# Q for 256 tokens at a time, two chunks to a bank, with half the lead

## The chip, the cores and the metric

The kernel runs on one Trainium2 chip, on all 8 NeuronCores, in one launch. Every core gets one of the 8 batch entries (4096 tokens of 1024 channels) and its own copy of the weights; the cores exchange nothing. The metric is the device time in microseconds of the slowest core.

## The reference

One layer: a linear attention with an exponential feature map, and behind it a linear layer with block-quantised operands, each with a layer norm ahead of it and a residual around it.

```python
def attn(x, W_qkv, W_proj, b_proj):          # 16 heads of 64
    q, k, v = split(x @ W_qkv.T)
    q = exp(-0.5 * q ** 2); k = exp(-0.5 * k ** 2)
    kv = einsum('bhnd,bhne->bhde', k, v)      # sum over all 4096 tokens
    z = 1.0 / (einsum('bhnd,bhd->bhn', q, k.sum(axis=2)) + 1e-06)
    out = einsum('bhnd,bhde,bhn->bhne', q, kv, z)
    return out @ W_proj.T + b_proj
def ffn(x, weight, bias):                     # blocks of 32 along the inputs
    # rows of x and of weight: scale = max|block| / 7.5, values rounded to fp6 (e2m3)
    return dequant(x) @ dequant(weight).T + bias
x = x + attn(layernorm(x)); x = x + ffn(layernorm(x))
```

## The kernel before

A core's 4096 tokens are 32 tiles of 128. Each engine has its own hand-written program; semaphores with counts order them. There is no planner: the order in which an engine's program calls its functions is the order of its work.

**Stage 1 (to about 291 us)** goes once over all tiles: load, layer norm, transposes into `lnT` (which holds all normalised tokens, channels on the partitions), K and V matmuls (`kv_group`, line 263), squares and exponentials of K on ScalarE, and the sum over tokens of K times V in three PSUM banks (`kv_acc`, line 271). The FFN weight is quantised on the way.

**The prologue** follows. K times V, block-diagonal, is transposed and multiplied into the projection weight, 16 `merge` matmuls (line 301) whose results VectorE (line 513) and ScalarE (line 646) copy by turns to `wk_sb`. Normalising the rows of `out` and projecting them then becomes one matmul with this merged weight. Biases are loaded when stage 1 ends; GpSimd adds the first to four tiles of `x` at once (line 691).

**Stage 2** goes once more over the tiles. Q is made in chunks, `q_chunk(i)`: 128 of the 1024 output channels for 512 tokens, so 8 chunks for a super tile of 4 tiles and 64 in all; 8 matmuls of 512 columns (line 284) fill one of the banks `mm[0]` and `mm[1]`. For every chunk ScalarE takes the square out of the bank (line 588) and the exponential into a slot of `qs` (line 592), a ring of 16 slots of 512 columns in the former V weights. `den(i)` (line 293) multiplies the slot by the block-diagonal sums of K, `z_exp(i)` (lines 596 and 600) makes 1/z of it by a logarithm and an exponential on ScalarE, and `normalise_q(i)` (line 509) multiplies the slot by it on VectorE.

Iteration n of the main loop has, on TensorE: chunks 2n + 8 and 2n + 9, the first half of `proj(n)` (line 316), a `den`, the transposes of tile n - 2, the second half of `proj(n)`, the other `den`, and `ffn(n - 2)` (line 326, 16 matmuls). VectorE has the quantisation of tile n - 1 (lines 452 to 460), `residual1(n)` (line 521), the statistics of the second layer norm (lines 526 to 531), both `normalise_q` and `residual2(n - 2)` (line 537). ScalarE has two `q_exp`, the copy of the transposes (line 570), two `z_exp` and the second layer norm (lines 605 to 613). GpSimd adds the biases (lines 691 and 695); the second waits until this iteration's two `normalise_q` are over. SyncE stores a finished tile and loads the tile 8 later.

Ten chunks are thus made ahead of the second iteration, eight ahead of the loop and two in iteration 0, and iterations 28 to 33 have none. Of the waits, `q_chunk(i)` waits for the square of chunk i - 2, `den(i)` for the exponential of chunk i and the logarithm of chunk i - 1, and `proj(n, 0)` for the normalised chunks of its super tile, if n is the first tile of it.

Of the kernel before, what the change touches and what calls it, by code (L numbers as in the profile page):

```python
# [16 lines left out]
NTOK = 4096  # L17
# [5 lines left out]
def build_nc():  # L23
# [19 lines left out]
    wv = sbt("wv_sb", [128, 8 * D], BF16)  # L43
# [130 lines left out]
        return vt[:, 2048 + (i % 2) * 512:2048 + (i % 2 + 1) * 512]  # L174

    def qs(i):
        return wv[:, (i % 16) * 512:(i % 16 + 1) * 512]

    def lnT_tile(c, n):
        return lnT[:, c * NTOK + n * 128:c * NTOK + (n + 1) * 128]  # L180
# [1 line left out]
    def w_cols(w, c, o, width=512):  # L182
        return w[:, c * D + o:c * D + o + width]
# [60 lines left out]
    def tensor_program(e):  # L244
# [22 lines left out]
        def kv_acc(n):  # L267
# [6 lines left out]
                             stop=(n == NT - 1 and c in (2, 5, 7)), skip_group_check=True)  # L274
            m.then_inc(kvm, 1)

        def q_chunk(i):
            st, c8 = divmod(i, 8)
            if i >= 2:
                e.wait_ge(qsq, i - 1)  # L280
            else:
                e.wait_ge(ksq, 2 * NT - 1 + i)
            for c in range(8):
                m = e.matmul(mm[i % 2], w_cols(wq, c, 128 * c8, 128),  # L284
                             lnT[:, c * NTOK + st * 512:c * NTOK + (st + 1) * 512],
                             start=(c == 0), stop=(c == 7))
            m.then_inc(qmm, 1)

        def den(i):
            e.wait_ge(qex, i + 1)  # L290
            if i >= 1:
                e.wait_ge(zln, i)
            e.matmul(kvp[2], ksbd[:, 128 * (i % 8):128 * (i % 8 + 1)], qs(i),  # L293
                     start=True, stop=True).then_inc(dmm, 1)

        def merge(i):
            c, h = i // 2, i % 2
# [4 lines left out]
                     start=True, stop=True).then_inc(mcm, 1)  # L302

        def proj(n, g):
            st = n // 4
            if n > 0:
                if g == 0:
                    e.wait_ge(rs1, n)
            elif g == 0:
                e.wait_ge(mcv, 8)  # L310
            else:
                e.wait_ge(mca, 8)
            for c in range(8):
                if n % 4 == 0 and g == 0:
                    e.wait_ge(qzc, 8 * st + c + 1)
                m = e.matmul(mm[2 + g], qs(8 * st + c)[:, (n % 4) * 128:(n % 4 + 1) * 128],  # L316
                             w_half(wk, c, g), start=(c == 0), stop=(c == 7))
            m.then_inc(mmm, 1)

# [49 lines left out]
        kv_acc(NT - 1)  # L369
        q_chunk(2)  # L370
        q_chunk(3)
        q_chunk(4)
        e.wait_ge(kvd, 1)
        transposes(kvbd, ("kv", 0))
        q_chunk(5)
        e.wait_ge(ksd, 1)
        e.wait_ge(wp_s, 16)
        e.wait_ge(tev, use_no[("kv", 0)] + 1)
        for i in range(16):
            if i % 4 == 0:  # L380
                den(i // 4)
            merge(i)
        q_chunk(6)
        den(4)
        q_chunk(7)
        den(5)

        for n in range(NT + 2):  # L390
            i = 2 * n + 8
            if i < 64:
                q_chunk(i)
                if n == 0:
                    den(6)
                q_chunk(i + 1)
                if n == 0:
                    den(7)
            if n < NT:
                proj(n, 0)  # L400
            if i < 64:
                den(i)
            if n >= 2:
                e.wait_ge(xq, n - 1)
                transposes(xds(n - 2), ("q", n - 2))
            if n < NT:
                proj(n, 1)
            if i < 64:
                den(i + 1)
            if n >= 2:  # L410
                ffn(n - 2, 0)
                ffn(n - 2, 1)

    def vector_program(e):
# [121 lines left out]
            e.wait_ge(fmm, 2 * n + 2)  # L536
            e.tensor_tensor(x, ffp[:], x, ALU.add).then_inc(rs2, 1)  # L537

        for i in range(4, 6):
            normalise_q(i)  # L540
        for n in range(NT + 2):
            i = 2 * n + 8
            if n == 0:
                normalise_q(6)
                normalise_q(7)
            if 1 <= n <= NT:
                e.wait_ge(nr2, n)
                if n >= 3:
                    e.wait_ge(ttr, use_no[("q", n - 3)] + 1)
                quant(l2s(n - 1), xds(n - 1), xq)  # L550
            if n < NT:
                residual1(n)
                stats2(n)
            if i < 64:
                normalise_q(i)
                normalise_q(i + 1)
            if n >= 2:
                residual2(n - 2)

    def scalar_program(e):  # L560
# [25 lines left out]
        def q_exp(i):  # L586
            e.wait_ge(qmm, i + 1)
            e.activation(sqs(i), mm[i % 2], AF.Square).then_inc(qsq, 1)  # L588
            e.drain()  # L589
            if i % 8 == 0 and i >= 16:  # L590
                e.wait_ge(mmm, i - 8)
            e.activation(qs(i), sqs(i), AF.Exp, scale=-0.5).then_inc(qex, 1)

        def z_exp(i):
# [42 lines left out]
            q_exp(i)  # L637
        evict(("kv", 0), kvT.rearrange("p (c i) -> p c i", c=8))
        q_exp(4)
        q_exp(5)  # L640
        for i in range(16):
            if i % 4 == 0:
                z_exp(i // 4)
            if i % 2 == 1:
                e.wait_ge(mcm, i + 1)
                e.activation(w_half(wk, i // 2, 1), (mm[3] if i % 4 == 1 else kvp[1]), AF.Copy,
                             bias=0.0).then_inc(mca, 1)
        q_exp(6)
        z_exp(4)
        q_exp(7)  # L650
        z_exp(5)
        for n in range(NT + 2):
            i = 2 * n + 8
            if i < 64:
                q_exp(i)
                if n == 0:
                    z_exp(6)
                q_exp(i + 1)
                if n == 0:
                    z_exp(7)  # L660
            if n >= 2:
                if n >= 4:
                    e.wait_ge(fmm, 2 * (n - 3))
                evict(("q", n - 2), xdT(n - 2).rearrange("p (c i) -> p c i", c=8))
            if i < 64:
                z_exp(i)
                z_exp(i + 1)
            if n < NT:
                norm2(n)

    def gpsimd_program(e):
        e.iota(ident[:].bitcast(I16), [[-1, 128]], base=0, channel_multiplier=1,
               allow_small_or_imprecise_dtypes=True).then_inc(iot, 1)

        def load_half(dst, src, h, done):
            e.dma_start(out=dst[:, 4096 * h:4096 * (h + 1)], in_=src[:, h, :]).then_inc(done, 16)

        e.wait_ge(xld[2], 16)  # L680
        load_half(wk, wk_d, 0, wk_s[0])
        load_half(wk, wk_d, 1, wk_s[1])
        load_half(wv, wv_d, 0, wv_s[0])
        load_half(wv, wv_d, 1, wv_s[1])
        e.wait_ge(nrm, 12)
        e.dma_start(out=wq[:].rearrange("p (c o) -> p c o", c=8), in_=wq_d[:, :, :]).then_inc(wq_s, 16)
        e.dma_start(out=wpv.rearrange("p (c o) -> p c o", c=8), in_=wp_d[:, :, :]).then_inc(wp_s, 16)

        def add_bp(n):
            e.wait_ge(xld[n % 8], x_loaded(n))  # L690
            e.tensor_tensor(xs2(n), xs2(n), bp_bc, ALU.add).then_inc(xb, 1)  # L691

        def add_bf(n):
            e.wait_ge(nr2, n + 1)
            e.tensor_tensor(xs2(n), xs2(n), bf_bc, ALU.add).then_inc(xf, 1)  # L695

        e.wait_ge(bia, 32)
        for n in range(3):
            add_bp(n)

        for n in range(NT + 1):
            if n + 3 < NT:
                if n >= 1:
                    e.wait_ge(xq, n)
                add_bp(n + 3)
            if n >= 1:
                e.wait_ge(qzc, min(2 * n + 10, 64))
                if n < NT:
                    e.wait_ge(st2, n + 1)
                add_bf(n - 1)  # L710
# [46 lines left out]
```

## Time and profile before

| | |
|---|---|
| median of 3 runs | 701.09 us (699.2 to 703.57) |
| the profiled execution | 702.65 us |
| its span on the slowest core, core 3 | 701.1 us |
| spans of the other cores | 690.7 to 697.3 us |
| mean granted clock of TensorE | 0.988 to 0.992 |
| TensorE busy | 637.5 us, 3480 matmuls |
| VectorE busy | 447.4 us |
| ScalarE busy | 384.4 us |
| GpSimd busy | 155.3 us |

All rows below are of core 3 in this one execution, unless they name another core. The start of an instruction is counted from the core's first one. Times of matmuls in groups overlap: a matmul is shown from its start until its last result, while the next already runs, so the pace is read from one group's start to the next one's.

### The profile page before, as it was taken

The page shows a single profiled execution, that of the slowest core. Times are in us where ns is not written, and L with a number is a line of the kernel's source. Part 1 is how long each engine was busy: PE and PEld are TensorE (multiplying, and loading weights), DVE is VectorE, ACT ScalarE, POOL GpSimd, SP SyncE. Part 2 cuts the span into 40 slices and gives each one's busy share as a digit, 9 for nine tenths or more (in the row PEclk, how much of TensorE's full clock was granted, in tenths as well). Part 3 has the DMA queues.
Part 4 walks back from the last instruction along what each step waited for, and adds up shares of the span by engine and source line. Part 5 has one row for each costly group of instructions (what it writes and reads, how often), then busy time and mean ns, then how long its engine had stood idle before and what let it go on. Part 6 is the DMA issues. An engine that isn't in the chain of part 4 may idle for free.

```text
span 701.1 us, 11098 instructions; the slowest of 8 cores (690.7 to 701.1 us)
## 1 busy us (share of the span) xinstructions
PE 637.5 (91%) x3480; PEld 305.8 (44%) x3480; DVE 447.4 (64%) x681; ACT 384.4 (55%) x658; POOL 155.3 (22%) x75
## 2 busy tenths in 40 slices
PE   1699999889999999978799999999999999999756
PEld 1245545445445445433344444444444444444322
DVE  5133464654665665353777777787877777778774
ACT  3333444354444445487767667676666666765321
POOL 1000000000000000050444444444444434443321
PEclk9999999999999999999999999999999999999997
DMA  6990109923302321012022222222222231311102
GB/s 167 190 242 32 61 1 203 182 97 121 122 27 94 132 81 61 24 68 90 1 90 91 91 91 90 91 93 89 96 85 102 80 115 66 121 61 60 61 35 86
DMA packets 16185, 64.68 MB, mean 92 GB/s; under 512 B 1792, under 2 KB 1792, under 8 KB 15360
## 3 DMA queue, kind: packets, MB, share of 16 engines
q1 hardware_dynamic: 15264, 55.58, 22.5%
q0 software_dynamic: 864, 8.39, 7.6%
q8 instruction: 30, 0.49, 0.3%
q14 instruction: 27, 0.22, 0.1%
HBM read 55.57 MB, written 16.78 MB: 103 GB/s over the span
## 4 chain that ended last, share of the span: by engine, by line
PE 70%; DMA 11%; DVE 7%; DVEq 3%; ACT 3%; issue 3%; ACTq 3%; POOL 0%; SPq 0%; POOLq 0%
PE ffp L326 14%; PE mm L284 14%; PE att L316 13%; PE mm L263 11%; PE att L263 11%; DMA xr<-x 6%; DMA wv_sb<-wv 5%; PE tr L249 4%; PE kvp L293 2%; DVE y L458 2%; DVE am L452 2%; DVEq L525 2%; ACTq L589 1%; PE ffp L271 1%; DVE xdb L460 1%
## 5 line engine op out<-in xcount | busy, mean ns | idle before, releaser
L691 POOL TENSOR_TENSOR xr<-xr,kt 128x1024 f32<-128x1024 f32 x32 | 75.5, 2362 | 329.5 <-DMA kt<-bffn 194.9
L326 PE MATMUL ffp<-wd_sb,ln_tm 128*128 128x512 bf16 x512 | 118.8, 386 | 11.2 <-ACT ln_tm L570 11.2
L316 PE MATMUL att<-wk_sb,wv_sb 128*128 128x512 bf16 x512 | 122.3, 382 | 4.7 <-DVE xr L521 2.8
L263 PE MATMUL mm<-wk_sb,lnT 128*128 128x512 bf16 x480 | 116.3, 388 | 8.1 <-DMA wk_sb<-wk 5.5
L284 PE MATMUL mm<-lnT,wq_sb 128*128 128x512 bf16 x512 | 116.0, 379 | 0.0
L263 PE MATMUL att<-wv_sb,lnT 128*128 128x512 bf16 x480 | 109.7, 379 | 0.0
L447 DVE CAST vt<-att 128x512 bf16<-128x512 f32 x60 | 41.5, 691 | 102.5 <-PE att L263 102.5
L695 POOL TENSOR_TENSOR xr<-xr,kt 128x1024 f32<-128x1024 f32 x32 | 75.6, 2363 | 99.3 <-DVE wv_sb L509 75.2
L326 PEld LDWEIGHTS ffp<-wd_sb,ln_tm 128*128 128x128 bf16 x512 | 48.8, 99 | 72.5 <-issue 17.7
L284 PEld LDWEIGHTS mm<-lnT,wq_sb 128*128 128x128 bf16 x512 | 50.0, 98 | 59.5
L316 PEld LDWEIGHTS att<-wk_sb,wv_sb 128*128 128x128 bf16 x512 | 48.8, 98 | 59.3 <-issue 7.7
L263 PEld LDWEIGHTS mm<-wk_sb,lnT 128*128 128x128 bf16 x480 | 46.4, 99 | 60.7 <-issue 12.9
L564 ACT ACTIVATE lv<-mv,eps 128x1 f32<-128x1 f32 x32 | 9.4, 293 | 105.9 <-DVE mv L433 105.9
L263 PEld LDWEIGHTS att<-wv_sb,lnT 128*128 128x128 bf16 x480 | 45.5, 98 | 48.2
L452 DVE TENSOR_REDUCE am<-l 128x32 f32<-128x1024 f32 x40 | 48.7, 1218 | 22.2 <-ACT l L613 22.2
L521 DVE TENSOR_TENSOR xr<-att,xr 128x1024 f32<-128x1024 f32 x32 | 39.2, 1224 | 36.1 <-PE att L316 36.1
L570 ACT ACTIVATE ln_tm<-tr 128x1024 bf16<-128x1024 bf16 x32 | 32.7, 1020 | 35.0 <-PE tr L249 35.0
L460 DVE TENSOR_TENSOR xdb<-y,s 128x1024 bf16<-128x1024 fp8e4 x40 | 49.0, 1225 | 3.3 <-issue 0.4
L458 DVE TENSOR_TENSOR y<-l,inv 128x1024 fp8e4<-128x1024 f32 x40 | 49.0, 1225 | 3.0
L588 ACT ACTIVATE sqb<-mm 128x512 f32<-128x512 f32 x64 | 38.0, 594 | 21.2 <-PE mm L284 21.1
L580 ACT ACTIVATE sqb<-mm 128x512 f32<-128x512 f32 x60 | 35.1, 585 | 23.0 <-PE mm L263 22.8
L537 DVE TENSOR_TENSOR xr<-ffp,xr 128x1024 f32<-128x1024 f32 x32 | 39.2, 1224 | 10.0 <-PE ffp L326 6.7
(70 smaller groups left out, 671.8 us busy)
## 6 DMA issues: line engine op xcount, KB each, us to landing
xr<-x SPq DMA_DIRECT2D x64, 512.0 KB, 4.2
out<-xr SPq DMA_DIRECT2D x32, 512.0 KB, 2.6
l<-wf SPq DMA_DIRECT2D x8, 512.0 KB, 5.0
wk_sb<-wk POOLq DMA_DIRECT2D x2, 1024.0 KB, 17.4
wv_sb<-wv POOLq DMA_DIRECT2D x2, 1024.0 KB, 32.4
wq_sb<-wq POOLq DMA_DIRECT2D x1, 2048.0 KB, 22.0
xr<-wp POOLq DMA_DIRECT2D x1, 2048.0 KB, 35.3
kt<-bproj SPq DMA_DIRECT2D x1, 512.0 KB, 4.1
```

The source lines that it names most:

```text
L263: m = e.matmul(mm[i % 4], lnT_tile(c, n), w_half(w, c, h), start=(c == 0), stop=(c == 7))
L284: m = e.matmul(mm[i % 2], w_cols(wq, c, 128 * c8, 128), lnT[:, c * NTOK + st * 512:c * NTOK + (st + 1) * 512], start=(c == 0), stop=(c == 7))
L316: m = e.matmul(mm[2 + g], qs(8 * st + c)[:, (n % 4) * 128:(n % 4 + 1) * 128], w_half(wk, c, g), start=(c == 0), stop=(c == 7))
L326: m = e.matmul(kvp[g], xdT(n)[:, 128 * c:128 * (c + 1)], w_cols(wd, c, 512 * g), start=(c == 0), stop=(c == 7))
L447: e.tensor_copy(vts(n)[:, 520 * h:520 * (h + 1)].rearrange("p (b k) -> p b k", k=130)[:, :, 0:128], mm[group_no[("v", h, n)] % 4].rearrang ...
L452: e.tensor_reduce(am[:], blk(src), AX.X, ALU.max, apply_absolute_value=True)
L458: e.tensor_tensor(blk(y8[:]), blk(src), inv[:].broadcast_to([128, 32, 32]), ALU.mult, saturate=False)
L460: e.tensor_tensor(blk(dst), blk(y8[:]), s6[:].broadcast_to([128, 32, 32]), ALU.mult).then_inc(done, 1)
L521: e.tensor_tensor(x, att[:], x, ALU.add).then_inc(rs1, 1)
L537: e.tensor_tensor(x, ffp[:], x, ALU.add).then_inc(rs2, 1)
L691: e.tensor_tensor(xs2(n), xs2(n), bp_bc, ALU.add).then_inc(xb, 1)
L695: e.tensor_tensor(xs2(n), xs2(n), bf_bc, ALU.add).then_inc(xf, 1)
```

## The change

A super tile becomes 2 tiles (256 tokens). `q_chunk(i)` now makes two channel chunks of 128 for 256 tokens, side by side in the two halves of the bank, with 16 matmuls of 256 columns; there are 4 chunks to a super tile and 64 in all, as before. `den(i)` becomes two matmuls of 256 columns. Squares, exponentials, logarithms and `normalise_q` still take a whole chunk of 512 columns. The ring `qs` has 8 slots. `proj(n)` takes its 8 stationary operands from the halves of 4 slots. Chunks run two tiles ahead instead of four: six of them are made ahead of the loop, none in iteration 0, and chunks 2n + 4 and 2n + 5 in iterations 1 to 29. The waits for ring slots and normalised chunks, and that of GpSimd, are counted accordingly.

```diff
     def qs(i):
-        return wv[:, (i % 16) * 512:(i % 16 + 1) * 512]
+        return wv[:, (i % 8) * 512:(i % 8 + 1) * 512]
...
         def q_chunk(i):
-            st, c8 = divmod(i, 8)
+            st, p = divmod(i, 4)
...
-            for c in range(8):
-                m = e.matmul(mm[i % 2], w_cols(wq, c, 128 * c8, 128),
-                             lnT[:, c * NTOK + st * 512:c * NTOK + (st + 1) * 512],
-                             start=(c == 0), stop=(c == 7))
+            for j in range(2):
+                for c in range(8):
+                    m = e.matmul(mm[i % 2][:, 256 * j:256 * (j + 1)],
+                                 w_cols(wq, c, 128 * (2 * p + j), 128),
+                                 lnT[:, c * NTOK + st * 256:c * NTOK + (st + 1) * 256],
+                                 start=(c == 0), stop=(c == 7), skip_group_check=True)
             m.then_inc(qmm, 1)
 
         def den(i):
...
-            e.matmul(kvp[2], ksbd[:, 128 * (i % 8):128 * (i % 8 + 1)], qs(i),
-                     start=True, stop=True).then_inc(dmm, 1)
+            for j in range(2):
+                k = 2 * (i % 4) + j
+                m = e.matmul(kvp[2][:, 256 * j:256 * (j + 1)], ksbd[:, 128 * k:128 * (k + 1)],
+                             qs(i)[:, 256 * j:256 * (j + 1)], start=True, stop=True,
+                             skip_group_check=True)
+            m.then_inc(dmm, 1)
...
         def proj(n, g):
-            st = n // 4
+            st = n // 2
...
-                if n % 4 == 0 and g == 0:
-                    e.wait_ge(qzc, 8 * st + c + 1)
-                m = e.matmul(mm[2 + g], qs(8 * st + c)[:, (n % 4) * 128:(n % 4 + 1) * 128],
+                if n % 2 == 0 and g == 0 and c % 2 == 0:
+                    e.wait_ge(qzc, 4 * st + c // 2 + 1)
+                o = 256 * (c % 2) + 128 * (n % 2)
+                m = e.matmul(mm[2 + g], qs(4 * st + c // 2)[:, o:o + 128],
...
         kv_acc(NT - 1)
         q_chunk(2)
         q_chunk(3)
-        q_chunk(4)
         e.wait_ge(kvd, 1)
         transposes(kvbd, ("kv", 0))
-        q_chunk(5)
+        q_chunk(4)
...
             merge(i)
-        q_chunk(6)
-        den(4)
-        q_chunk(7)
-        den(5)
+        q_chunk(5)
...
         for n in range(NT + 2):
-            i = 2 * n + 8
-            if i < 64:
+            i = 2 * n + 4
+            if 0 < n and i < 64:
                 q_chunk(i)
-                if n == 0:
-                    den(6)
                 q_chunk(i + 1)
-                if n == 0:
-                    den(7)
...
# ScalarE, q_exp; z_exp and q_exp are then ordered like den and q_chunk above
-            if i % 8 == 0 and i >= 16:
-                e.wait_ge(mmm, i - 8)
+            if i % 4 == 0 and i >= 8:
+                e.wait_ge(mmm, i - 4)
...
# GpSimd, ahead of add_bf(n - 1)
-                e.wait_ge(qzc, min(2 * n + 10, 64))
+                e.wait_ge(qzc, min(2 * n + 6, 64))
```

VectorE's program loses the `normalise_q` calls that stood ahead of the loop, and its loop counts from 2n + 4.

## Rows read from the trace of the kernel before

**Rows 1.** The page: busy time; the chain that ended last, by engine.

```profile
PE 637.5 (91%) x3480; PEld 305.8 (44%) x3480; DVE 447.4 (64%) x681; ACT 384.4 (55%) x658; POOL 155.3 (22%) x75
...
PE 70%; DMA 11%; DVE 7%; DVEq 3%; ACT 3%; issue 3%; ACTq 3%; POOL 0%; SPq 0%; POOLq 0%
```

**Rows 2.** Groups by line, engine and shape: busy us, mean ns; idle before.

```profile
L284 PEld LDWEIGHTS mm<-lnT,wq_sb 128*128 128x128 bf16 x512 | 50.0, 98 | 59.5
```

**Rows 3.** Order of time, TensorE, steady loop: start us, us, engine, line, count.

```profile
467.91 3.62 PE L284 MATMUL mm<-lnT,wq_sb 128*128 128x512 bf16 x16
...
471.37 1.89 PE L316 MATMUL att<-wk_sb,wv_sb 128*128 128x512 bf16 x8
...
473.31 0.61 PE L249 MATMUL tr<-ident,xdb 128*128 128x128 bf16 x8
...
473.75 1.89 PE L316 MATMUL att<-wk_sb,wv_sb 128*128 128x512 bf16 x8
...
479.44 3.62 PE L284 MATMUL mm<-lnT,wq_sb 128*128 128x512 bf16 x16
```

**Rows 4.** Order of time, TensorE, 24 narrow matmuls of stage 1.

```profile
55.94 0.51 PE L271 MATMUL ffp<-vt,kt 128*128 128x129 bf16 x6
...
57.35 1.89 PE L263 MATMUL mm<-wk_sb,lnT 128*128 128x512 bf16 x8
```

**Rows 5.** Busy time by engine: a steady tile, a tail tile, the prologue.

```profile
core 3: us, PE busy (x) PEld busy (x) DVE busy (x) ACT busy (x) POOL busy (x), PEclk, DMA share, GB/s
...
483.00:494.53 11.53, 11.41 (x60) 5.27 (x58) 9.01 (x14) 7.93 (x13) 4.74 (x2) 1.00 0.26 93
...
648.99:659.08 10.09, 7.67 (x41) 3.44 (x42) 8.22 (x12) 2.94 (x5) 3.63 (x2) 1.00 0.13 54
...
291.33:327.90 36.57, 29.09 (x139) 12.78 (x138) 15.87 (x35) 27.59 (x47) 9.46 (x4) 1.00 0.25 87
```

**Rows 6.** Order of time, TensorE, prologue; in brackets the idle time before.

```profile
302.60 0.38 PE L293 MATMUL kvp<-wv_sb,ksbd 128*128 128x512 bf16 x1
...
312.59 1.89 PE L284 MATMUL mm<-lnT,wq_sb 128*128 128x512 bf16 x8
...
321.68 0.38 PE L293 MATMUL kvp<-wv_sb,ksbd 128*128 128x512 bf16 x1 [0.44 <-ACT vt L596]
...
325.51 0.38 PE L316 MATMUL att<-wk_sb,wv_sb 128*128 128x512 bf16 x1 [1.93 <-DVE wv_sb L509]
...
327.90 3.62 PE L284 MATMUL mm<-lnT,wq_sb 128*128 128x512 bf16 x16
```

**Rows 7.** Order of time, ScalarE, GpSimd and VectorE, prologue.

```profile
301.13 1.02 ACT L570 ACTIVATE xdb<-tr 128x1024 bf16<-128x1024 bf16 x1 [0.87 <-PE tr L249]
...
304.46 0.67 ACT L596 ACTIVATE vt<-kvp,eps 128x512 f32<-128x512 f32 x1
...
301.07 9.46 POOL L691 TENSOR_TENSOR xr<-xr,kt 128x1024 f32<-128x1024 f32 x4 [194.87 <-DMA kt<-bffn]
...
305.94 2.38 DVE L509 TENSOR_TENSOR wv_sb<-wv_sb,vt 128x512 bf16<-128x512 bf16 x1 [1.35 <-ACT vt L600]
...
313.47 0.41 DVE L509 TENSOR_TENSOR wv_sb<-wv_sb,vt 128x512 bf16<-128x512 bf16 x1
```

**Rows 8.** Order of time: waits of tiles 1 and 2; normalised Q.

```profile
334.84 0.38 PE L293 MATMUL kvp<-wv_sb,ksbd 128*128 128x512 bf16 x1 [1.60 <-ACT wv_sb L592]
...
344.86 0.38 PE L293 MATMUL kvp<-wv_sb,ksbd 128*128 128x512 bf16 x1 [2.51 <-ACT wv_sb L592]
...
340.99 0.76 DVE L509 TENSOR_TENSOR wv_sb<-wv_sb,vt 128x512 bf16<-128x512 bf16 x2
...
478.82 0.76 DVE L509 TENSOR_TENSOR wv_sb<-wv_sb,vt 128x512 bf16<-128x512 bf16 x2
```

**Rows 9.** Granted clock: core 1, one stretch; core 3, mean.

```profile
308.00:314.00 6.00, 5.80 (x22) 2.23 (x21) 4.08 (x7) 4.80 (x9) 0.68 (x1) 0.78 0.27 90
...
core 3: 701.1 us, clock 0.988
```

More of the change, by code:

```diff
@@ L537, in residual2 @@
             e.tensor_tensor(x, ffp[:], x, ALU.add).then_inc(rs2, 1)
-        for i in range(4, 6):
-            normalise_q(i)
         for n in range(NT + 2):
[L542 to L545, printed above, removed]
+            i = 2 * n + 4
             if 1 <= n <= NT:
@@ L639, in scalar_program @@
         q_exp(4)
-        q_exp(5)
         for i in range(16):
@@ L647, in scalar_program @@
                              bias=0.0).then_inc(mca, 1)
[L648 to L651, printed above, removed]
+        q_exp(5)
         for n in range(NT + 2):
-            i = 2 * n + 8
-            if i < 64:
+            i = 2 * n + 4
+            if 0 < n and i < 64:
                 q_exp(i)
-                if n == 0:
-                    z_exp(6)
                 q_exp(i + 1)
-                if n == 0:
-                    z_exp(7)
             if n >= 2:
```

## The prediction

> **What bounds the kernel now.** I read the page first, then the grouped instructions, then the order of time of three stretches. TensorE is busy in 637.5 of 701.1 us and has 70% of the chain that ended last [rows 1]: what counts is TensorE's work and its idle time. The order of time splits the part after the key/value stage into three pieces.
>
> In the steady loop one tile takes 11.53 us, from the Q matmuls at 467.91 to those at 479.44 [rows 3]. Its matmuls come to 3.46 (Q) + 3.46 (projection) + 3.46 (FFN) + 2 x 0.22 (denominators) + 0.44 (transposes) = 11.26 us, so that only 0.27 us is idle. VectorE is busy in 9.01 us of such a period, ScalarE in 7.93 [rows 5]: this stretch is bound by TensorE.
>
> In the tail, tiles 28 to 31 have no Q matmuls left to go with them. The period from tile 29's projection to tile 30's is 10.09 us with 7.67 us of TensorE and 8.22 of VectorE in it [rows 5], and the next is the same: each waits for VectorE's residual. A tile without Q costs 10.09 where TensorE's own work would be 7.7.
>
> In the prologue, from the first Q matmul at 291.33 to tile 1's Q at 327.90, 36.57 us pass [rows 5, 6]. Three things stand in it: ten Q chunks (six ahead of the block of merges, four behind), the block from 302.60 to 312.59, which ScalarE's and VectorE's copies bound, and small waits behind the block for z and for normalised Q [rows 6, 7].
>
> **Part 1, narrower matmuls.** Q goes from 512 matmuls (and as many weight loads [rows 2]) of 512 columns to 1024 of 256, the denominator from 64 (one a chunk) to 128: 576 more matmuls and weight loads. No 256-wide matmul runs now, so I bound it. 16 of 512 columns take 471.37 - 467.91 = 3.46 us, 216 ns each; 8 transposes of 128 columns, each with a load, take 0.44 us, 55.3 ns each [rows 3]; 24 of 129 columns take 57.35 - 55.94 = 1.41 us, 58.8 ns each [rows 4]. By columns alone 128 would be 54.0 and 129 be 54.4, so one instruction costs 1.3 to 4.4 ns of its own, though its load shows 98 ns [rows 2]: loads overlap. A gain is excluded, as no column is saved. Two of 256 for one of 512 cost +0 to +9 ns; I take +2.8, by the transposes, whose width like 256 is a multiple of 128. After the prologue 58 of 64 chunks are left: 58 x 9 replaced matmuls x 2.8 ns = **+1.5 us** (ends 0 and +4.7), all on the path, as TensorE has no gap there to give.
>
> One rule speaks against this. The Trainium skill (TensorE: Matmul & The Clock Gate, "Back-to-back issue gap") says that in a stream of load and matmul pairs 128-wide ones settle at about 81 ns, not at the isolated 56. By it, as an estimate, 576 more pairs at 25 ns would cost 14 us, and the change would end slower. The 24 pairs in a row at 58.8 ns [rows 4] don't bear it out.
>
> ScalarE's squares and exponentials, VectorE's normalising and the copies keep their sizes and counts. GpSimd and the DMA queues keep theirs; GpSimd's wait for normalised Q still means "this iteration's two". Q's ring falls from 16 to 8 slots: the exponential of chunk i now waits for projection i - 4, which is that of the tile before, just done at that time; its cover is that the two Q chunks stand behind it on TensorE (3.46 us). Nothing for that.
>
> **Part 2, the prologue.** Six chunks instead of ten come ahead of tile 1: 0 to 4 before the merges, 5 behind them. I walk it with the times of [rows 6, 7]; one chunk is 8 x 0.2186 = 1.75 us.
> - Chunks 0 to 3 and the last key/value sum (8 x 58.8 ns = 0.47): 291.33 + 4 x 1.75 + 0.47 = 298.80. Transposes to 299.24, chunk 4 to 300.99.
> - ScalarE takes 3.33 us from the copy of the transposes at 301.13 to the first z step at 304.46: the copy, 0.9, and chunks 4 and 5, 1.2 each. A copy starts 0.26 after its matmuls (chunk 5 began at 302.60 - 1.73 = 300.87, right behind the transposes). Now it finishes chunk 3 at 298.80 + 0.26 + 1.2 = 300.3, copies until 301.2, works off chunk 4 alone, and the first z step starts at 302.4. The block of merges moves with it: it ends at about 310.5, not 312.59. VectorE's first two normalising steps are stretched, the first to 2.38 us instead of 0.41, while GpSimd's four adds run from 301.07 to 310.53. The first two end with one of those adds (9.46 / 4 = 2.36 us each), so they move by a whole add; the third may become slow (+1), but the copies that the first projection needs stay within 312.1.
> - Chunk 5 runs to 312.3. The projection of tile 0 needs normalised chunks 0 to 3, the last by its seventh matmul, 1.3 us in; that one is ready at 313.88 - 1.5 = 312.4 at the latest. No wait. Projection, denominator, projection, denominator: 312.3 + 1.73 + 0.22 + 1.73 + 0.22 = 316.1.
> Tile 1's Q starts at 316.1 and not at 327.90: **-11.8 us**. The same another way: four chunks with their denominators, 4 x (1.73 + 0.22) = 7.8; the waits of 0.44 (twice) and 1.93 between them, 2.8 [rows 6]; 1.2 from the earlier block. Ends: -7.8, if every wait comes back elsewhere, and -12.6, if the block's end follows GpSimd's adds by a whole 2.36.
>
> What is late next: in tiles 1 and 2 TensorE waits 1.60 and 2.51 us for the exponentials behind the layer norm [rows 8]. These follow projection 0 through VectorE, so they move along and stay. New is that tile 2's projection needs what VectorE normalised in tile 1 (340.99 + 0.76 - 11.8 = 329.95); it starts at 328.65 and reaches those chunks at 329.5 and 330.0. The 0.1 us lies ahead of the 2.51 and is hidden.
>
> **Part 3, the tail.** Q's work isn't gone: tiles 28 and 29 now carry it. Two tiles of 10.09 and 10.08 become two of 11.53: 23.06 - 20.17 = **+2.9 us**. The first tile without Q, the last ones and the end stay as they are, later. Ends: both prices are rows of this stretch, so I allow 0.5 us either way for the passage from tiles with Q to tiles without.
>
> **Sum:** -11.8 + 1.5 + 2.9 = -7.4 us. The profiled execution, 702.65 with a span of 701.1, would be 695.2 with 693.7. The runs' median, 701.09, lies 1.6 below the former: 693.7.
>
> **Rivals.**
> 1. *The waits come back* (0.15). For: TensorE's gaps in the prologue are others' work, and ScalarE is busy in 27.59 of the 36.57 us [rows 5]. Against: the walk finds no engine that is later. It leaves -7.8 + 1.5 + 2.9 = -3.4: 697.7.
> 2. *The clock* (0.2). On core 1 the granted clock is 0.78 in 308 to 314 us, behind the gaps of its merges: part of it at the lower level, 1.2 GHz [rows 9]. The shorter prologue keeps its gaps, so such a stretch may now fall on dense work, on the slowest core too: 0.22 x 6 = +1.3 us, and with the upper end of part 1 (+3.2 more) +4.5: 695.0 to 698.2. It can go the other way (0.05 of the 0.2): core 3, the slowest here, has a mean clock of 0.988 where core 1 has 0.992, and (0.004 x 701) = 2.8 us of full clock may come back: 690.9.
> 3. *Slower: the weight loads show* (0.05). Q's stationary operands are 128-column slices, loaded for every 256 columns instead of 512. If a load could hide only behind the matmul before it, and did not overlap other loads, a part of its 98 ns [rows 2] would stand out of each of the 576 new pairs, in the steady loop. The change turns to a loss at (7.4 + 1.5) / 576 = 15 ns a pair; wholly in the open it would be 98 x 576 = 56 us: 748. Against it, pairs of 55 and 59 ns run with their loads [rows 3, 4]. The page named in part 1 gives a rule of this kind; by its figures this rival would end at 693.7 - 1.5 + 14 = 706.
> 4. *Normalised Q comes too late* (0.03, within 1%). Even tiles need what VectorE wrote one tile ago. In the steady loop it ends at 478.82 + 0.76 = 479.58, and the projection that needs it first does so at 479.44 + 3.46 + 0.86 = 483.76: 4.2 us to spare [rows 3, 8]. GpSimd's add stretched one such step by 2.0 us [rows 7]; only above 4.2 would 14 even tiles wait. A wait as long as ScalarE's 0.44 in the prologue [rows 6] in each would give 693.7 + 6.2 = 699.9.
>
> **How the numbers follow.** The forecast has 0.57, with a range of its own of 691.5 to 695.2 (part 1's lower end and 0.8 for the adds of GpSimd below, 1.5 of part 1's upper half above). To leave out no more than 2 in 10 I reach below to the 690.9 of a better clock and a little more and above over the first two rivals: 690.5 to 698.5. What a measurement of this kernel can tell from no change is about 1%, 7.0 us, or 694.1: the forecast lies only just beyond it. Faster by over 1%: 0.42 of the forecast's case and 0.05 of the clock's, 0.47; within 1%: the other 0.15 of the forecast, and 0.15, 0.15 and 0.03 of rivals 1, 2 and 4, 0.48; slower: rival 3, 0.05.
>
> **What would show it.** Right: sixteen 256-wide Q matmuls in 1.75 us and a period near 11.6 us; 24.8 us from the first Q matmul to tile 1's Q; no wait of the projection for normalised Q; Q in tiles 28 and 29, and 10.1 us for a tile after that. Wrong: a pitch above 112 ns; a wait on the normalising of tile 1 or on the copies of the merged weights; a period above 11.7; a low clock between 300 and 350 us on the slowest core.

## The result, and the profile after

The changed kernel took 693.46 to 696.16 us in four runs, median 694.6, against 703.49 us (median of 5) for the kernel before: ratio 0.9884, 95% interval 0.9851 to 0.9918. A fifth run took 770.53 us, in a slower state in which all its cores had a mean granted clock of 0.85 to 0.92 (with it the median is 695.08), and the ratios leave such runs out. In a later comparison, with 4 and 11 runs, the ratio was 0.9893 (0.9876 to 0.9910). On 701.1 us that is 8.1 and 7.5 us gained, where 7.4 were forecast.

The first interval is wide because runs of one kernel differ by up to 5 us. A good part of that is probably stage 1, in which the change has no part: within the profiled execution of the kernel before, the first Q matmul comes at 282.8 us on core 7 and at 291.3 on core 3, where VectorE waits 19.7 and 28.3 us for loads of `x`. That runs differ for the same reason was not shown.

The page of the profiled execution (694.07 us, core 5 the slowest) begins:

```profile
span 692.5 us, 12258 instructions; the slowest of 8 cores (684.7 to 692.5 us)
...
PE 635.6 (92%) x4056; PEld 359.6 (52%) x4056; DVE 448.3 (65%) x681; ACT 385.0 (56%) x658; POOL 155.1 (22%) x75
...
PE 74%; DMA 11%; DVE 6%; issue 2%; ACT 2%; DVEq 2%; ACTq 1%; SPq 0%; POOL 0%; POOLq 0%
```

TensorE has 576 matmuls and as many weight loads more than in [rows 1], and its loads are busy for 54 us more; its matmul time is not longer (2 us less; this core had a mean clock of 0.992, core 3 before 0.988). The 576 didn't cost what their loads show.

To be rid of stage 1, I read every run from a core's first Q matmul to that core's end, and take the median of the 8 cores. That stretch was 407.8 us before and is 400.9 now, 6.9 less. By parts, the median of the cores in each:

| | before | changed | predicted change |
|---|---|---|---|
| first Q matmul to tile 1's Q | 36.8 | 25.2 | -11.8 |
| tiles 1 and 2 | 23.3 | 23.3 | 0 |
| a tile of the steady loop, mean | 11.53 | 11.60 | +0.05 |
| last Q matmuls to the end | 71.0 (from tile 27) | 50.4 (from tile 29) | -20.2 |
| first Q matmul to the end | 407.8 | 400.9 | -7.4 |

The parts of the changed kernel come to some 400.5, not 400.9. On four of its cores a few us at the lower level of TensorE's clock, 1.2 GHz, fall on dense work, on core 5 ahead of tile 1's Q and on cores 2, 6 and 7 in tile 2, so that no part's median shows them. The stretch of these four is 401.2 to 402.0; on the other four, whose granted clock is 1.00 from 290 to 350 us, it is 400.3 to 400.6. In the kernel before no core has 1.00 there: six have 0.97 and two 0.94. On five of them this falls into gaps and the stretch is 407.7 to 407.9, on the other three it is 408.9 to 409.8. Without the price of the clock the gain is thus about 7.4; the means of the eight cores differ by 7.3.

The steady loop, TensorE in order of time (start, duration, engine, line, count), and the busy time of one tile by engine, as in [rows 3, 5]:

```profile
456.89 3.66 PE L286 MATMUL mm<-lnT,wq_sb 128*128 128x256 bf16 x32
460.38 1.89 PE L324 MATMUL att<-wk_sb,wv_sb 128*128 128x512 bf16 x8
...
468.46 3.66 PE L286 MATMUL mm<-lnT,wq_sb 128*128 128x256 bf16 x32
```

```profile
456.89:468.46 11.57, 11.46 (x77) 6.96 (x76) 9.02 (x14) 7.92 (x14) 4.73 (x2) 1.00 0.26 93
```

Thirty-two matmuls of 256 columns start within 3.49 us, 109.1 ns each, where sixteen of 512 took 3.46. The period is 11.57; a few tiles are longer by 0.03 to 0.3 us, the longest (11.85 to 11.88) the same one, tile 9, on all eight cores, which makes the mean 11.60.

The prologue on core 5, order of time on TensorE (in brackets the idle time before and who ended it), and its clock in a part of it:

```profile
291.31 3.66 PE L286 MATMUL mm<-lnT,wq_sb 128*128 128x256 bf16 x32
...
301.50 0.38 PE L298 MATMUL kvp<-wv_sb,ksbd 128*128 128x256 bf16 x2 [0.38 <-ACT xdb L565]
...
309.61 1.01 PE L308 MATMUL att<-xr,xdb 128*128 128x512 bf16 x2 [1.08 <-DVE wk_sb L513]
310.42 1.06 PE L308 MATMUL ffp<-xr,xdb 128*128 128x512 bf16 x2
311.27 2.58 PE L286 MATMUL mm<-lnT,wq_sb 128*128 128x256 bf16 x16
313.68 1.89 PE L324 MATMUL att<-wk_sb,wv_sb 128*128 128x512 bf16 x8
...
317.57 3.66 PE L286 MATMUL mm<-lnT,wq_sb 128*128 128x256 bf16 x32
```

```profile
308.00:314.00 6.00, 4.92 (x26) 2.93 (x25) 4.88 (x7) 3.82 (x8) 3.06 (x2) 0.72 0.21 63
```

Tile 1's Q comes 26.26 us after the first one. Behind the gaps of the merges the clock is 0.72 on average, part of it at the lower level, 1.2 GHz: the chunk at 311.27 takes 2.41 us to the next start and not 1.75. On core 3, which had full clock here, the same part takes 25.26:

```profile
310.33 1.37 DVE L509 TENSOR_TENSOR wv_sb<-wv_sb,vt 128x512 bf16<-128x512 bf16 x1
310.98 1.91 PE L286 MATMUL mm<-lnT,wq_sb 128*128 128x256 bf16 x16
...
312.22 0.67 DVE L513 CAST wk_sb<-ffp 128x512 bf16<-128x512 f32 x1
...
313.15 1.89 PE L324 MATMUL att<-wk_sb,wv_sb 128*128 128x512 bf16 x8 [0.26 <-DVE wk_sb L513]
...
317.04 1.15 PE L286 MATMUL mm<-lnT,wq_sb 128*128 128x256 bf16 x9
```

Here the last chunk starts 19.20 us after the first Q matmul (291.78), and the first projection waits for VectorE's last copy of the merged weights: 0.26 us by the row, 0.42 by the pace (310.98 + 1.75 = 312.73 against 313.15). Seven of the eight cores have this wait. The copy stands behind a normalising step that took 1.37 us instead of 0.41.

The tail, core 5: tile 29's Q, then the projections of tiles 30 and 31, which have no Q with them.

```profile
642.13 3.66 PE L286 MATMUL mm<-lnT,wq_sb 128*128 128x256 bf16 x32
...
653.71 1.89 PE L324 MATMUL att<-wk_sb,wv_sb 128*128 128x512 bf16 x8
...
661.47 1.89 PE L324 MATMUL att<-wk_sb,wv_sb 128*128 128x512 bf16 x8 [0.25 <-DVE xr L521]
```

Two tiles without Q are gone, as forecast. From projection to projection only one period without Q is left (7.76 us), the first one. In the kernel before the first one took 8.13, on core 3:

```profile
640.86 1.89 PE L316 MATMUL att<-wk_sb,wv_sb 128*128 128x512 bf16 x8
...
648.99 1.89 PE L316 MATMUL att<-wk_sb,wv_sb 128*128 128x512 bf16 x8 [0.61 <-DVE xr L521]
```

### The profile page after: what moved, and what is told of

The parts are those of the page before. It is cut to its first block, busy times and chain, and to the rows that moved or that the text cites. A ratio compares the mean times of both kernels' runs of the same rounds, so it can differ in the third digit from the quotient of the medians.

```text
span 692.5 us, 12258 instructions; the slowest of 8 cores (684.7 to 692.5 us)
## 1 busy us (share of the span) xinstructions
PE 635.6 (92%) x4056; PEld 359.6 (52%) x4056; DVE 448.3 (65%) x681; ACT 385.0 (56%) x658; POOL 155.1 (22%) x75
## 4 chain that ended last, share of the span: by engine, by line
PE 74%; DMA 11%; DVE 6%; issue 2%; ACT 2%; DVEq 2%; ACTq 1%; SPq 0%; POOL 0%; POOLq 0%
PE mm L286 15%; PE ffp L334 15%; PE att L324 14%; PE mm L263 11%; PE att L263 11%; DMA xr<-x 6%; DMA wv_sb<-wv 5%; PE tr L249 4%; PE kvp L298 3%; DVE y L458 1%; DVE am L452 1%; PE ffp L271 1%; DVE xdb L460 1%; DVEq L525 1%; ACTq L592 1%
## 5 line engine op out<-in xcount | busy, mean ns | idle before, releaser
L263 PE MATMUL mm<-wk_sb,lnT 128*128 128x512 bf16 x480 | 114.8, 384 | 8.7 <-DMA wk_sb<-wk 6.1
L286 PE MATMUL mm<-lnT,wq_sb 128*128 128x256 bf16 x1024 | 117.8, 273 | 0.0
L286 PEld LDWEIGHTS mm<-lnT,wq_sb 128*128 128x128 bf16 x1024 | 100.5, 98 | 18.4 <-issue 0.5
L263 PEld LDWEIGHTS mm<-wk_sb,lnT 128*128 128x128 bf16 x480 | 46.1, 99 | 60.4 <-issue 11.9
L452 DVE TENSOR_REDUCE am<-l 128x32 f32<-128x1024 f32 x40 | 48.7, 1218 | 20.2 <-ACT l L608 20.2
L583 ACT ACTIVATE sqb<-mm 128x512 f32<-128x512 f32 x64 | 38.1, 595 | 23.4 <-PE mm L286 23.3
## 6 DMA issues: line engine op xcount, KB each, us to landing
wq_sb<-wq POOLq DMA_DIRECT2D x1, 2048.0 KB, 21.1
```

The source lines that it names most:

```text
L263: m = e.matmul(mm[i % 4], lnT_tile(c, n), w_half(w, c, h), start=(c == 0), stop=(c == 7))
L286: m = e.matmul(mm[i % 2][:, 256 * j:256 * (j + 1)], w_cols(wq, c, 128 * (2 * p + j), 128), lnT[:, c * NTOK + st * 256:c * NTOK + (st + 1) ...
L452: e.tensor_reduce(am[:], blk(src), AX.X, ALU.max, apply_absolute_value=True)
```

## The experiments

All numbers in us; "the stretch" is the one from the first Q matmul to the end. My theory: the gain is the shorter lead, which takes Q work and its waits out of the prologue and puts a smaller part back in the tail; narrow matmuls only cost. The rivals were that the smaller super tile or the narrower matmuls bring it, and that weight loads show.

**Narrow matmuls alone**, in the kernel before:

```diff
-            for c in range(8):
-                m = e.matmul(mm[i % 2], w_cols(wq, c, 128 * c8, 128),
-                             lnT[:, c * NTOK + st * 512:c * NTOK + (st + 1) * 512], ...)
+            for j in range(2):
+                for c in range(8):
+                    m = e.matmul(mm[i % 2][:, 256 * j:256 * (j + 1)], w_cols(wq, c, 128 * c8, 128),
+                                 lnT[:, c * NTOK + st * 512 + 256 * j: ... + 256 * (j + 1)], ...)
```

The two matmuls of `den` are split alike.

> The kernel before with one thing changed: each 512-column matmul of Q and of the denominator is made as two of 256, each with its own weight load; order, lead and super tiles stay. I read the stretch from a core's first Q matmul to its end (median of the 8 cores: 407.8 us before, 400.9 with the whole change). Theory (the gain is the shorter lead, and narrow matmuls only cost): 576 pairs more at 2.5 to 2.8 ns, +1.5 us: 409.3, ratio 1.002. Rival (weight loads show): above 411. Rival (narrower matmuls themselves help, by finishing halves of a bank earlier): below 407.8.

Measured: ratio 1.0008 (0.9990 to 1.0026), the stretch 410.0: 2.2 more than before. The steady period is 11.60 on average here too, 1.7 for 24 tiles; the rest is the prologue, 37.6 instead of 36.8, in which five cores were longer at the lower clock (0.94 from 290 to 350 us), against two in the kernel before. Narrow matmuls don't help, and cost what was forecast within the noise.

**The old lead in the changed kernel** (`i = 2 * n + 8`, ring of 16 slots, chunks 5 to 9 and their denominators ordered as in the kernel before):

> The changed kernel with the old lead: super tiles of 256 tokens and 256-column matmuls, but ten chunks ahead of tile 1 and a ring of 16 slots, as before. Theory (lead): the gain is gone, the stretch from the first Q matmul to the end comes back to 409.3, less up to 1.9 us because tile 0's projection now needs four normalised chunks and not eight: 407.4 to 409.3. Rival (the smaller super tile alone brings the gain, since the first projection may start sooner): 400.9 to 403.

Measured: ratio 0.9992 (0.9970 to 1.0014), the stretch 409.0; 407.2 on each of the two cores that kept full clock to 350 us. One of them, core 6, has its first Q and tile 1's 35.12 us apart:

```profile
290.30 3.66 PE L286 MATMUL mm<-lnT,wq_sb 128*128 128x256 bf16 x32
...
325.42 3.66 PE L286 MATMUL mm<-lnT,wq_sb 128*128 128x256 bf16 x32
```

The gain is gone with the lead, but for the wait of the first projection, up to 1.9 us. Beyond that the smaller super tile brings nothing by itself; it is what allows the shorter lead, since a tile's chunks must all be made before its super tile's first projection.

**A lead of three** (`i = 2 * n + 6`, eight chunks ahead, ring of 16):

> The changed kernel with a lead of three tiles: eight chunks ahead of tile 1, ring of 16 slots. Theory: per tile of lead the prologue gives 2 x 1.95 us of Q and denominators and about 0.9 of waits, the tail takes 1.48 (11.57 instead of 10.09): 400.9 + 4.8 - 1.5 = 404.2. Rival (waits, not work: the prologue gets shorter only once all waits between den and z are gone): 407 or more, as with the lead of four.

Measured: ratio 0.9936 (0.9913 to 0.9959), the stretch 404.2, as forecast: prologue 29.9, last part 60.0 from tile 28's Q. Four, three and two tiles of lead give 409.0, 404.2 and 400.9: the gain falls from 4.8 to 3.3 for a tile. The clock has a part in these medians; by the quickest core of each kernel they are 407.2, 402.5 and 400.3. The ring has 16 slots at leads of four and three and 8 at a lead of two; its size alone was not varied.

**Q in matmuls of 128 columns**:

```diff
-            for j in range(2):
+            for k in range(4):
+                j, t = k // 2, k % 2
                 for c in range(8):
-                    m = e.matmul(mm[i % 2][:, 256 * j:256 * (j + 1)], w_cols(wq, c, 128 * (2 * p + j), 128),
-                                 lnT[:, c * NTOK + st * 256:c * NTOK + (st + 1) * 256], ...)
+                    m = e.matmul(mm[i % 2][:, 128 * k:128 * (k + 1)], w_cols(wq, c, 128 * (2 * p + j), 128),
+                                 lnT_tile(c, 2 * st + t), ...)
```

> The changed kernel with Q's matmuls cut once more, to 128 columns (2048 of them, each with its own weight load); everything else as in the change. Theory (loads overlap each other, 55.3 ns a pair as in the transposes): 32 in 1.77 us instead of 16 in 1.75, 64 chunks: +1.5 us, the stretch 402.4, ratio to before 0.99. Rival (a stream of load and matmul pairs settles at a load's pace; by the Trainium skill's page TensorE: Matmul & The Clock Gate, Back-to-back issue gap, an estimate of 81 ns at 128 columns): 32 x 81 = 2.6 us a chunk, +54 us. Wholly shown loads of 98 ns: more.

TensorE in order of time, and the group of the loads with its busy time, mean ns of one and idle time before:

```profile
458.63 3.74 PE L287 MATMUL mm<-lnT,wq_sb 128*128 128x128 bf16 x64
462.21 1.89 PE L325 MATMUL att<-wk_sb,wv_sb 128*128 128x512 bf16 x8
```

```profile
L287 PEld LDWEIGHTS mm<-lnT,wq_sb 128*128 128x128 bf16 x2048 | 117.0, 98 | 6.8
```

Sixty-four pairs take 3.58 us, 55.9 ns each, though each load shows 98 ns and they come one after the other in a burst four times as long as before. Ratio 0.9925 (0.9899 to 0.9951), the stretch 403.3: 0.9 more than expected, from the period, 11.65 in most tiles. This is where the rule of the Trainium skill (TensorE: Matmul & The Clock Gate, "Back-to-back issue gap") could have shown, about 81 ns for 128 columns; the trace doesn't agree with it. Loads don't bound this stream.

**Normalised Q later.** First by one instruction: `normalise_q` behind `residual2(n - 2)`.

> The changed kernel with VectorE's two normalising steps moved behind residual2, so each tile's normalised Q is ready 1.3 us later. Theory (4.2 us to spare in the steady loop, measured from the normalising to the projection of the next even tile): no change of the period, 11.57 us, and of the stretch from the first Q matmul to the end, 400.9 us on the median core, +-0.8 for the clock. Rival (the margin is nearly used up): 14 even tiles wait up to 1 us each, 405 to 415.

Cores 4 to 7 had stretches of a lower clock (0.81) in stage 1 and in the loop in this execution, so I read cores 0 to 3: the periods from tile 3's Q to tile 29's sum to 301.3 to 301.6, as in the changed kernel (301.3 to 301.7). No tile waits. The part after tile 29's Q is 51.3 instead of 50.4: the order matters a little where VectorE bounds, which the forecast of no change had left out. The whole stretch of these cores is 400.6 to 402.8.

Then by a whole quantisation: `normalise_q(i - 2)` and `(i - 1)` behind `quant` of the next iteration, and GpSimd's wait counted down by two.

> The changed kernel with the two normalising steps moved behind the next tile's quantisation, about 6.9 us later than in the change; GpSimd's wait is counted to match, so its adds don't move. Theory: the margin of 4.2 us is overrun by some 2.7 us; every even tile's first projection waits that long, 14 x 2.7 = 38 us: the stretch 439, with a wait of the projection for the normalised chunks in even tiles and none in odd ones. Rival (slack elsewhere takes it up, since VectorE is busy in only 9 of 11.57 us): below 410.

Order of time on TensorE, core 0, an even tile:

```profile
485.71 3.66 PE L286 MATMUL mm<-lnT,wq_sb 128*128 128x256 bf16 x32
489.20 1.03 PE L324 MATMUL att<-wk_sb,wv_sb 128*128 128x512 bf16 x4
494.19 1.01 PE L324 MATMUL att<-wk_sb,wv_sb 128*128 128x512 bf16 x2 [3.96 <-DVE wv_sb L509]
496.68 1.01 PE L324 MATMUL att<-wk_sb,wv_sb 128*128 128x512 bf16 x2 [1.48 <-DVE wv_sb L509]
```

On VectorE and GpSimd, the same core:

```profile
493.62 2.91 DVE L509 TENSOR_TENSOR wv_sb<-wv_sb,vt 128x512 bf16<-128x512 bf16 x2
493.91 2.34 POOL L678 TENSOR_TENSOR xr<-xr,kt 128x1024 f32<-128x1024 f32 x1 [4.71 <-DVE xdb L460]
```

The place was right, the size wrong: the stretch is 514.5, not 439. The wait is 3.96 + 1.48 = 5.4 us per even tile and not 2.7. The quantisation releases GpSimd's add, and that now meets the normalising: 2.9 us for the pair instead of 0.76, which is the second wait. The first wait alone is 1.3 more than forecast; why was not taken apart. And behind each such wait the clock is down: the two matmuls at 496.68 take 0.81 us to the next start where 0.43 is usual, and the mean granted clock is 0.925 against 0.992. Two tiles take 30.7 us where they took 23.1, so of 7.6 us only 5.4 are waiting.

**GpSimd's first adds later** (`e.wait_ge(mcv, 8)` ahead of them):

> The changed kernel with GpSimd's first bias adds held back until VectorE has copied its last part of the merged weights. Theory (a GpSimd add in flight holds up VectorE's normalising in the block of merges: 2.4, 1.4 and 1.4 us instead of 0.41, and its copies behind it): these take 0.41 to 0.43, the projection of tile 0 no longer waits 0.3 us, tile 1's Q starts 0.4 us or more earlier: 24.8 instead of 25.2 from the first Q matmul. Rival (ScalarE's z steps and copies set the pace of the block): VectorE's steps get short, the block doesn't.

Core 6, in order of time:

```profile
306.48 0.43 DVE L509 TENSOR_TENSOR wv_sb<-wv_sb,vt 128x512 bf16<-128x512 bf16 x1 [0.43 <-ACT vt L595]
...
312.28 1.91 PE L286 MATMUL mm<-lnT,wq_sb 128*128 128x256 bf16 x16
...
313.37 2.44 DVE L509 TENSOR_TENSOR wv_sb<-wv_sb,vt 128x512 bf16<-128x512 bf16 x1 [0.40 <-ACT vt L595]
```

This kernel ran once (695.58 us), so only its trace is read. The first three normalising steps take 0.42 us, and the last chunk comes 18.40 us after the first Q matmul (293.88), instead of 19.1 and 18.8 on the median core of the two profiles of the change. The fourth then meets the adds (2.44), and the projection waits 0.47 for it. Tile 1's Q comes after 24.7 us on all eight cores, as expected, 0.5 earlier than in the first profile of the change (25.2) and 0.2 than in the second (24.9). So an add in flight did hold the block up, by 0.4 to 0.7 us; only part of that reached tile 1.

**A lead of one tile**: super tiles of 128 tokens, four channel chunks of 128 to a bank, `i = 2 * n + 2`, four chunks ahead:

> One step further than the change: super tiles of 128 tokens, four channel chunks to a bank, matmuls of 128 columns, a lead of one tile, four chunks ahead of tile 1. Theory (the gain of the prologue ends where VectorE's copies of the merged weights end): these are over 1.2 us earlier, the chunk that ran behind the merges hides nothing any more, tile 1's Q starts 1.9 us earlier; the tail takes 1.5, the narrower matmuls 0.075 us in each of 27 tiles as in the run with 128 columns, 2.0: 402.5 for the stretch, no gain over 400.9. Rival (each tile of lead is worth 3.3 us, as between leads of four and two): 399.6.

TensorE, core 3:

```profile
299.57 0.38 PE L297 MATMUL kvp<-wv_sb,ksbd 128*128 128x128 bf16 x4 [2.12 <-ACT xdb L562]
...
307.70 1.06 PE L307 MATMUL ffp<-xr,xdb 128*128 128x512 bf16 x2
310.23 5.48 PE L323 MATMUL att<-wk_sb,wv_sb 128*128 128x512 bf16 x16 [1.47 <-DVE wk_sb L510]
315.55 3.74 PE L286 MATMUL mm<-lnT,wq_sb 128*128 128x128 bf16 x64
```

The stretch is 405.1 (on cores 0 to 3 it is 404.6 to 405.1; the others had stretches of a lower clock, 0.81, in stage 1 and in the loop), 4.2 worse than the change, and 2.6 worse than I expected. The chunks that had stood beside the merges are missing: TensorE waits 2.12 us ahead of the block and 1.47 behind it, and the clock falls. The 16 matmuls of the projection take 5.32 us to the next start and not 3.46. The prologue is 26.3 on the median core; core 5, with full clock from 306 us, has 22.65. That is where the rule of 3 to 5 us for a tile of lead ends: the chunks in question fill gaps.

**Filled gaps**: transposes of the identity into the bank of the transposes, which nobody reads.

```diff
+        def fill(k):
+            for c in range(k):
+                e.transpose(tr[:, 128 * (c % 8):128 * (c % 8 + 1)], ident[:], ident[:])
...
         for i in range(16):
+            fill({4: 8, 5: 8, 8: 16, 12: 16}.get(i, 0))
...
                 proj(n, 0)
+            fill({1: 24, 2: 32}.get(n, 0))
```

> The changed kernel with TensorE's gaps filled: 8 or 16 transposes of the identity, whose results nobody reads, ahead of four of the merges, 24 ahead of tile 1's and 32 ahead of tile 2's first denominator, where TensorE waits 0.5 to 2.3 us. Theory (gaps bring the clock down, and a low stretch costs 0.7 to 1.5 us where it falls on dense work): no core has a low stretch between 290 and 350 us, all 8 cores have a stretch from first Q to end within 0.5 us, at 400.4. Rival (the low stretches there have another cause): three or four cores still have one. Rival (the filler delays the merges): the prologue grows from 25.2 to 26 or more.

Core 1 in a window (columns as in [rows 5]):

```profile
290.00:350.00 60.00, 57.57 (x466) 39.17 (x464) 42.04 (x73) 41.95 (x71) 21.46 (x9) 1.00 0.20 71
```

Between 290 and 350 us no core is ever at 1.2 GHz: cores 0 to 3 have 1.00 throughout, cores 4 to 7 have stretches of 0.81 there as they have in stage 1 and the loop. With everything together, below, all eight cores have 1.00 there, with the same filler. In the changed kernel four of eight cores are at 1.2 GHz for a while in its first profile and five in its second. So the gaps cause these stretches. Cores 0 to 3 have a stretch of 399.6 to 400.9, against 400.3 to 401.8 in the changed kernel: filling the gaps is worth up to 1.5 us on a core that would have had a low clock on dense work. The prologue is 24.75. The spread of the four cores is 1.3 and not 0.5, and since cores 4 to 7 set this kernel's times, these can't be set against the change.

**ScalarE's copy for tile 30 ahead of tile 31's layer norm**: in the iteration of tile 31 the copy of the next iteration is made before `norm2(n)`.

> The changed kernel with one step of ScalarE's program moved: the copy of tile 30's transposes comes ahead of tile 31's layer norm, so the FFN of tile 30 starts near 672.5 instead of 677.1 us (core 5 of the run recorded). Theory (it only stood in the way of tile 31's transposes): 0.9 us off the last 50.4. But TensorE's gap of 5.7 us moves from ahead of the FFN of tile 30, which ran at half clock, to ahead of tile 31's, which ends the kernel; if the clock falls there, up to 3.4 us are added. I expect the second to win: the part from tile 29's Q to the end 51 to 53. Rival (the clock has no part in it): 49.5.

Core 3:

```profile
675.27 5.30 PE L334 MATMUL ffp<-wd_sb,ln_tm 128*128 128x512 bf16 x16 [3.56 <-DVE xr L537]
682.08 0.61 PE L249 MATMUL tr<-ident,xdb 128*128 128x128 bf16 x8 [1.51 <-DVE xdb L460]
684.06 3.61 PE L334 MATMUL ffp<-wd_sb,ln_tm 128*128 128x512 bf16 x16 [1.37 <-ACT ln_tm L565]
```

I bet on the wrong side. The FFN of tile 30 doesn't start at 672.5: it also waits for `residual2(29)`, which frees its banks, so the gap ahead of the last FFN is 1.5 + 1.4 us and not 5.7. The last FFN runs at full clock on six of eight cores, and the part after tile 29's Q is 49.6 there (51.2 and 51.3 on the other two). The stretch is 400.0, 0.9 better than the change in its first profile and 1.3 better than in its second. The time shows none of it: ratio 0.9907 (0.9884 to 0.9930).

**Everything together**, the three edits with 20 matmuls of filler behind the FFN of tile 30, and the changed kernel again beside it:

> The changed kernel with three edits together: filled gaps in the prologue as in the run before, GpSimd's first adds held back, and ScalarE's copy of tile 30 moved ahead with 20 matmuls that nobody reads behind the FFN of tile 30, so that TensorE has no long gap ahead of the last FFN. Theory (gaps cost clock, and the clock costs time): 24.4 us from the first Q matmul to tile 1's, no low clock until 680 us, 49.5 from tile 29's Q to the end, 399.3 in all against 400.9: ratio to before 0.984 to 0.986, and 0.4% faster than the changed kernel. Rival (what ends the kernel is VectorE's chain, and the filler only adds to it): no faster than the changed kernel.

> The changed kernel once more, as the measure for the last kernel of this group. As recorded: ratio 0.988 to before, 400.9 us from the first Q matmul to the end on the median core, three or four cores with a low clock between 290 and 350 us.

The changed kernel: 0.9893 (0.9876 to 0.9910), the stretch 401.3. All together: 0.9896 (0.9869 to 0.9922), the stretch 401.6, so neither the 0.984 to 0.986 nor the 399.3 that I expected. Core 5 of the latter:

```profile
673.95 5.30 PE L338 MATMUL ffp<-wd_sb,ln_tm 128*128 128x512 bf16 x16 [3.55 <-DVE xr L546]
679.09 4.48 PE L421 MATMUL mm<-wd_sb,ident 128*128 128x512 bf16 x20
683.41 0.61 PE L249 MATMUL tr<-ident,xdb 128*128 128x128 bf16 x8
```

The prologue is 24.7 on every core, with full clock; the rest is given back. The filler was sized for an FFN that ends at 676; it ended at 679.1, and the 4.3 us of filler hold up the last transposes by 2.9 us: VectorE had their operand ready at 680.5. The part after tile 29's Q is 52.2, not 49.5. No kernel here beats the changed one beyond what the runs can tell. The filled prologue with the moved copy and without the filler of the tail wasn't tried; an estimate from the parts is 401.6 - 52.2 + 49.6 = 399.0.

## Why the prediction was right or wrong

The forecast of 693.7 us lies 0.9 us below the median of 694.6. The kernel before had 703.49 beside it and not the 701.09 that the forecast started from, so the ratios are the better measure: -8.1 and -7.5 where -7.4 was forecast. That the parts come this close is in part luck: two of the things that the prediction listed as signs of being wrong did turn up, a wait on the copies of the merged weights and a low clock between 300 and 350 us on the slowest core, and other things made up for them. By steps:

- **Narrow matmuls**: 2.8 ns for each replaced matmul were taken; 3.49 - 3.46 us for sixteen is about 2. The bounds from the 128- and 129-column rows held. What I had left out are the few tiles that take up to 0.3 us more; with them it is 0.07 per tile, 1.7 in 24 tiles. They come with the narrow matmuls (the kernel before has none in 24 tiles on eight cores, the one with narrow matmuls alone has them); why was not tried.
- **The prologue**: -11.8 forecast, -11.6 measured (-11.3 on core 3, which had full clock here in both, 36.57 to 25.26; in the second profile of the change the median is 24.9, so -11.9). The block's end came where the walk put it: 19.2 us after the first Q matmul in both. The step "no wait" failed, by 0.42 us of pace on seven of eight cores. I had allowed the third normalising step to become slow, but said that the copies behind it stay within 312.1, 20.8 us after the first Q matmul; it did become slow, and on core 3 the last copy ended at 312.89, 21.1 us after it. The run with later adds shows that GpSimd's adds did it. The second way of adding up the 11.8 was no check of the first: the block's end moved by 2.1 us, of which 1.75 is a chunk that the 7.8 hold already, so the 1.2 is too much by 0.9, and by the pace the waits of [rows 6] are longer than the 2.8 put there; the two slips cancel.
- **What is late next**: the waits of tiles 1 and 2 moved along (23.3 in both), and tile 2's wait for tile 1's normalised Q stayed hidden.
- **The tail**: +2.9 forecast, 2 x 11.57 - (71.0 - 50.4) = +2.5 measured. The first tile without Q, which was to stay as it is, takes 7.76 instead of 8.13, and that is the difference. The 10.1 us that were to follow it can't be seen: at this lead no second such period is left.
- **Rival 1** (the waits come back): no; the runs with leads of four and three show work and waits leaving together.
- **Rival 2** (the clock): it happened, on core 5, the slowest, in the prologue (+1.0) and on three cores in tile 2 (+1.4), as against the 1.3 it was priced at. But in the kernel before three cores had paid 1.2 to 2.1 for such stretches as well, its slowest core the most, so the two nearly cancel. The price was right and the net sign was left open; that it came out near nothing is luck. The runs with filled gaps show that the gaps are its cause.
- **Rival 3** (loads show): excluded up to four loads for each old one.
- **Rival 4** (normalised Q late): the margin read, 4.2 us, is still there (467.83 + 0.76 against 468.46 + 3.49 + 0.86). Moved by 1.3 us nothing waits, moved by a quantisation every even tile does. Had it happened, my price of 0.44 per tile would have been far too low.

That the change is faster by over 1% had 0.47, within 1% had 0.48: the sum lay on the line between them, and both comparisons fell just beyond it, with the line inside both intervals.

## What to carry to other kernels

When a producer runs ahead of its consumer, each step of lead is work done in the prologue, before the loop can start, and missing in the tail where another engine bounds; take the shortest lead for which the time between the last producer step and first use still covers the latency, and read that margin in the trace. It pays until the chunks taken away are those that filled a gap of the bounding engine. A walk through one stage by durations of the trace, engine by engine, gave 11.8 where 11.6 came out; what it missed were operations that slow one another, so look for them wherever the walk moves one of them.

## What the runs showed of the hardware

- A weight load that shows 98 ns cost next to nothing beside a matmul of 256 or even 128 columns: pairs ran at 109.1 and 55.9 ns, in bursts of 32 and 64, which is 2 and 7 ns more for each matmul of 512 columns replaced (216).
- A wait on TensorE cost more than its length: 5.4 us of waiting per two tiles lengthened them by 7.6, since the granted clock fell behind it. Transposes that nobody reads, put into gaps of 0.5 to 2.3 us, kept the clock off its lower level, 1.2 GHz, between 290 and 350 us on all eight cores in two kernels.
- A VectorE product of two operands of 128x512 that takes 0.41 us alone took 1.4 to 2.5 us with a GpSimd addition in flight (1.37 to 2.46 in the change on core 5, 2.44 with later adds).
